# Eight turns of the first row maxima inside the projection, through two banks as a single slot

## The chip, the cores and the metric

The kernel runs on one core of a Trainium2 chip. The metric is the device time of one execution in microseconds; the median of three runs of the kernel before is 2053.7 us.

## What is computed

Two transformer-like blocks with adaptive normalisation over x of shape 4 x 1024 x 128. Block 0 is a state-space scan and a mixture of experts. Block 1 is an attention with a position bias, and then a causal attention with its own mixture. The change touches only the two attentions of block 1, each with 16 heads of size 8. Cut to the core:

```python
q = split_heads(queries @ Wq.T)            # biased attention, 4 x 16 x 1024 x 8
att = einsum('bhqd,bhkd->bhqk', q, k) / sqrt(HS)
att = softmax(att + compute_bias(rel_emb, t, t), axis=-1)
o = einsum('bhqk,bhkd->bhqd', att, v) @ Wo.T
...
q = (x @ q_w + q_b) / sqrt(HEAD)           # causal attention, same sizes
scores = where(tril, einsum('bhqd,bhkd->bhqk', q, k), neg)
ctx = einsum('bhqk,bhkd->bhqd', softmax(scores), v)
```

## The kernel before

Both attentions go through `attend`, with `causal` False and then True. Each begins with `projection`, whose engine programs (`first.sync`, `first.tensor` and so on) stand ahead of the attention's own in the same block.

**The projection** has NCH = 8 chunks of 512 tokens, two for each of the four batches. For a chunk TensorE multiplies q and k (L725, one 512-column fp32 product each) and v (L730, four 128-column products). ScalarE writes the first bf16 part of q and k (L746), VectorE forms the remainder (L780) and copies v (L786), ScalarE rounds the remainder to a second bf16 part (L751), and GpSimd leaves the third (L760). TensorE may be at most two chunks ahead of VectorE, since banks 0 to 5 are used twice in turn (L722, L723). The parts of a batch are written to memory by six stores of 256 KB, issued by SP (L708). The staging buffer holds two batches, so ScalarE waits before chunk 4 for batch 0's stores and before chunk 6 for batch 1's (L745). SP issues the twelve loads of the first unit's operands (`load_operands`, L809) after batch 1's stores, once batch 0's have landed (L712). At the end SP waits for all stores (L715), and only then issues unit 1's loads (L1082).

**The attention** has 16 units (a batch and four heads). In each unit's first pass the row maxima are found in *turns*: two matmuls into a slot of two banks (L1129) and one reduction of VectorE over both (L1225). `turn_list` makes the order of all turns. Turns 0 to 15 (biased) or 0 to 7 (causal) belong to the first half of unit 0. After two further turns comes an item that transposes the maxima (L1117), whose negated copy (L1222) SP copies into the operands as an extra row (L1056). Slots are `A_BANK + 2 * (x % 2)`, banks 0 to 3, so turn x waits for the reduction of turn x - 2 (L1124). The score pairs of the second pass (L1155) are exponentiated by ScalarE (L1261) and multiplied with the values (L1174). The first score pair waits for the row of maxima (L1148) and goes through banks 4 to 6; bank 7 sums the output.

`plan` computes, with costs written by hand, which turns stand behind which score pair. All of it is fixed when the kernel is built. Ahead of the first score pair stand BEFORE_FIRST items, 25 in the biased attention and 17 in the causal one. In the biased attention FLIPS = 12 fp32 products of 512 columns (L1186) stand among them, one behind every second turn; ScalarE copies their results back (L1241), after its last wait of the projection (L754), and the first score pair waits for the last copy.

Of the kernel before, what the change touches and what calls it, by code (L numbers as in the profile page):

```python
# [26 lines left out]
NCH = TOK // CH  # L27
# [648 lines left out]
def projection(nc, k, a):  # L676
# [25 lines left out]
    def sync(sp):  # L702
        for b in range(B):
            for n in range(3):
                for o in range(2):
                    sp.wait_ge((part1, part2, rest2)[n][o], PER * (b + 1))

                    sp.dma_start(a.qk[o, :, n if o else 2 - n, :, b * L:(b + 1) * L],  # L708
                                 parts[:, b % 2, o, n, :]).then_inc(stored[b % 2], 16)
            if b == 1:  # L710

                sp.wait_ge(stored[0], 6 * 16)  # L712
                load_operands(sp, k, a, 0, 0)
        for s in range(2):
            sp.wait_ge(stored[s], B // 2 * 6 * 16)  # L715

    def tensor(pe):
        pe.wait_ge(halved, 2)
        for i in range(NCH):
            if i >= 2:  # L720
                for o in range(2):
                    pe.wait_ge(rest1[o], i - 1)  # L722
                pe.wait_ge(v_kept, i - 1)  # L723
            for o in range(2):
                ins = nc.tensor.matmul(k.ps[:, 2 * o + i % 2, :], w[:, o, :], k.hT[:, i * CH:(i + 1) * CH],  # L725
                                       start=True, stop=True)
                ins.then_inc(done, 1)
            for j in range(4):
                t = 4 * i + j
                ins = nc.tensor.matmul(k.ps[:, 4 + i % 2, j * P:(j + 1) * P], k.hT[:, t * P:(t + 1) * P],  # L730
                                       w[:, 2, :], start=True, stop=True)
            ins.then_inc(v_done, 1)

        for o in range(2):
            pe.wait_ge(rest1[o], NCH)
        pe.wait_ge(v_kept, NCH)
# [28 lines left out]
        for o in range(2):  # L765
            pool.wait_ge(rest2[o], NCH)

    def vector(dve):
        dve.wait_ge(loaded, (4 if a.causal else 3) * 16)
        nc.vector.tensor_scalar(w[:, 0, :], w[:, 0, :], HD ** -0.5, None, ALU.mult).then_inc(halved, 1)  # L770
        nc.vector.tensor_scalar(bias[:, 0:1], bias[:, 0:1], HD ** -0.5, None, ALU.mult).then_inc(halved, 1)
        nc.vector.memset(a.v[:, :, :, HD:VA], 1.0).then_inc(ones_set, 1)
        dve.wait_ge(halved, 2)
        for i in range(NCH):
            s = i % SLOTS
            for o in range(2):
                dve.wait_ge(part1[o], i + 1)
                if i >= SLOTS:
                    dve.wait_ge(rest2[o], i - SLOTS + 1)
                nc.vector.scalar_tensor_tensor(rest[:, s, o, :], k.ps[:, 2 * o + i % 2, :], bias[:, o:o + 1],  # L780
                                               part(o, 0, i), ALU.add, ALU.subtract).then_inc(rest1[o], 1)
            dve.wait_ge(v_done, i + 1)
            out = a.v[:, 4 * i:4 * i + 4, :, 0:HD]
            src = k.ps[:, 4 + i % 2, :].rearrange("p (t h d) -> p t h d", h=H, d=HD)
            row = a.vb[:].rearrange("p (t h d) -> p t h d", t=1, d=HD).broadcast_to([P, 4, H, HD])
            nc.vector.tensor_tensor(out, src, row, ALU.add).then_inc(v_kept, 1)  # L786

    first = Core()
    first.sync, first.tensor, first.scalar, first.gpsimd, first.vector = sync, tensor, scalar, gpsimd, vector
# [23 lines left out]
def attend(nc, k, a):  # L813
# [108 lines left out]
    ITEMS = turn_list()  # L922
# [75 lines left out]
    STEPS, BEFORE_FIRST = plan()  # L998

    with ExitStack() as c:  # L1000
# [31 lines left out]
        def where(u):  # L1032
            return u // NG, u % NG

        def slot_of(x):
            return A_BANK + 2 * (x % 2)

        def bank_of(u, t):
            return (u * NB_ + t) % NBANK
# [5 lines left out]
        with nc.Block() as block:  # L1045
# [56 lines left out]

            @block.tensor
            def _(pe):
                first.tensor(pe)

                def top_turn(x):
                    u, half, t = ITEMS[x]
                    b, g = where(u)
# [11 lines left out]
                        pe.wait_ge(loads[g], (b + 1) * NLOAD)  # L1121

                    if x >= 2:
                        pe.wait_ge(a_read, x - 1)  # L1124
                    pair, i, k0, k1 = t
                    diag = causal and k0 <= i * P < k1
                    for s in range(2):
# [58 lines left out]
                    nc.tensor.matmul(k.ps[:, B_BANK + f % NBANK, :], k.cst[:, C_FLIP:C_FLIP + P],  # L1186
                                     near_flat[:, f * CH:(f + 1) * CH], start=True, stop=True).then_inc(flipped, 1)

                for x in range(BEFORE_FIRST):
                    top_turn(x)  # L1190
                    if x % 2 and x // 2 < FLIPS:
                        flip(x // 2)
                if FLIPS:
                    pe.wait_ge(near_kept, FLIPS)

# [13 lines left out]

            @block.vector  # L1210
            def _(dve):
                first.vector(dve)
                for x, (u, half, t) in enumerate(ITEMS):
                    b, g = where(u)
                    slot = slot_of(x)
                    dve.wait_ge(a_filled, x + 1)
                    if t is None:

                        if u:
                            pb, pg = where(u - 1)  # L1220
                            dve.wait_ge(mrow[pg][half], (pb + 1) * HG * 16)
                        nc.vector.tensor_scalar(negm[:, half, :], k.ps[0:HG * HB, slot, 0:P], -1.0, None, ALU.mult).then_inc(a_read, 1)  # L1222
                        continue
                    pair, i, k0, k1 = t
                    nc.vector.tensor_reduce(top[:, k0 // CH, half, :, pair, i % HB], k.ps[:, slot:slot + 2, 0:k1 - k0],  # L1225
                                            AX.X, ALU.max).then_inc(a_read, 1)
                    if x == reduced_by[u, half] and (half == 1 or not causal):

                        dve.wait_ge(a_read, x + 1)
                        nc.vector.tensor_tensor(top[:, 0, half, :, :, :], top[:, 0, half, :, :, :], top[:, 1, half, :, :, :],  # L1230
                                                ALU.max).then_inc(joined, 1)

                dve.wait_ge(few_in, (B - 1) * 16)
                nc.vector.reciprocal(few, few).then_inc(inverted, 1)
# [918 lines left out]
```

## Time and profile before

| | us |
|---|---|
| median of three runs | 2053.7 (2053.7 to 2054.04) |
| the profiled execution | 2050.28 |
| its span | 2048.6 |
| TensorE busy | 1669.4 (81%) |
| VectorE busy | 1526.2 (75%) |
| ScalarE busy | 1175.5 (57%) |
| GpSimd busy | 845.5 (41%) |
| row-maximum reductions, biased (L1225) | 588.6 in 512 |
| row-maximum reductions, causal (L1225) | 348.7 in 384 |

Times in the rows below are microseconds from the start of the span. PEclk is the clock that was granted to TensorE, 1.0 being 2.4 GHz. The biased projection begins with its first matmul at 479.06 and ends at 505, the biased attention reaches to about 1150; the causal projection's first matmul is at 1240.21, it ends at 1266, the causal attention reaches beyond 1700. The mixtures of experts stand before and after.

### The profile page before, as it was taken

The numbers are of one execution on the slowest core, as the hardware profiler recorded it, in microseconds if no ns is written. First come the engines' busy times: TensorE is split into PE (matmuls) and PEld (weight loads), VectorE is DVE, ScalarE is ACT, GpSimd is POOL, SyncE is SP. The second block draws the span as 40 slices with busy tenths as digits, with TensorE's granted clock in tenths as the row PEclk, the third lists the DMA queues.
The fourth block names the chain that finished last, engine by engine and source line by source line (L and its number), as shares of the span: only waits on it lengthen the run. The fifth ranks groups of instructions, "written<-read, shape, count | busy, mean of one in ns | idle before, by whom it ended". The sixth has DMA issues, their size and how long they took to land. (4 is left out here: it accounts for less than half of the span.)

```text
span 2048.6 us, 42003 instructions
## 1 busy us (share of the span) xinstructions
PE 1669.4 (81%) x15556; PEld 801.0 (39%) x15556; DVE 1526.2 (75%) x2697; ACT 1175.5 (57%) x2162; POOL 845.5 (41%) x1066
## 2 busy tenths in 40 slices
PE   5799999997899999999999727799999895501992
PEld 2666666664233333332333224233333332400771
DVE  4768788876899999999999377688888883650224
ACT  2322222225699898998988714487777775300332
POOL 1100000006488878878778525121212121175454
PEclk8789999998999999999999857699999998655996
DMA  2186000004111001001110035111111113111444
GB/s 81 63 136 92 0 0 0 0 0 143 34 21 37 20 22 37 20 22 30 27 22 5 20 90 154 34 34 32 36 39 39 39 24 93 53 47 53 137 134 144
DMA packets 96026, 103.06 MB, mean 50 GB/s; under 512 B 28289, under 2 KB 62801, under 8 KB 95345
## 3 DMA queue, kind: packets, MB, share of 16 engines
q1 hardware_dynamic: 91760, 92.33, 18.9%
q0 software_dynamic: 4096, 8.43, 1.2%
q8 instruction: 112, 1.84, 0.4%
q14 instruction: 58, 0.47, 0.1%
HBM read 63.65 MB, written 36.80 MB: 49 GB/s over the span
## 5 line engine op out<-in xcount | busy, mean ns | idle before, releaser
L1225 DVE TENSOR_REDUCE ba_at_top<-ps 128x2 f32<-128x1024 f32 x512 | 588.6, 1217 | 19.2 <-PE ps L1129 17.4
L1261 ACT ACTIVATE ba_at_ring<-ps 128x512 f32<-128x512 f32 x1024 | 556.8, 597 | 65.0 <-PE ps L1155 51.4
L1307 POOL TENSOR_TENSOR ba_at_ring<-ba_at_ring,rb_near 128x256 f32<-128x256 f32 (+2 forms) x640 | 482.3, 783 | 148.8 <-ACT ba_at_ring L1261 142.7
L1225 DVE TENSOR_REDUCE ca_at_top<-ps 128x2 f32<-128x1024 f32 (+3 forms) x384 | 348.7, 954 | 72.5 <-PE ps L1139 35.1
L1261 ACT ACTIVATE ca_at_ring<-ps 128x512 f32<-128x512 f32 (+1 forms) x640 | 318.7, 553 | 103.5 <-PE ps L1155 101.6
L1155 PE MATMUL ps<-qop,kop 49*128 49x512 bf16 (+3 forms) x1792 | 321.3, 367 | 37.2 <-DMA qop<-ca_at_negm 9.2
L1174 PE MATMUL ps<-ba_at_ring,ba_at_low 128*32 128x256 f32 (+1 forms) x4864 | 329.6, 358 | 12.7 <-ACT ba_at_osb L1248 9.9
L1129 PE MATMUL ps<-kop,qop 48*128 48x512 bf16 (+3 forms) x1792 | 313.9, 366 | 27.4 <-DVE ca_at_top L1225 10.0
L1297 POOL TENSOR_SCALAR_AFFINE_SELECT ca_at_ring<-ca_at_ring 128x512 f32<-128x512 f32 x128 | 79.7, 634 | 363.8 <-ACT ca_at_ring L1261 363.7
L520 ACT ACTIVATE gm_sg<-ps,gm_bias 128x512 f32<-128x512 f32 x128 | 87.9, 687 | 235.5 <-PE ps L460 235.5
L1155 PEld LDWEIGHTS ps<-qop,kop 49*128 49x128 bf16 x1792 | 81.4, 93 | 353.6 <-ACT ba_at_ring L1261 187.8
L1174 PE MATMUL ps<-ca_at_ring,ca_at_low 128*32 128x256 f32 (+1 forms) x2816 | 193.2, 356 | 13.2 <-issue 8.2
L1174 PEld LDWEIGHTS ps<-ba_at_ring,ba_at_low 128*32 128x32 f32 x4864 | 103.7, 108 | 170.5 <-issue 106.3
L604 DVE SCALAR_TENSOR_TENSOR gm_y<-ps,gm_w,gm_y 128x128 f32 (+1 forms) x512 | 144.0, 344 | 31.0 <-DVE gm_bef L377 16.9
L466 PEld LDWEIGHTS ps<-gm_w,gm_hc 128*128 128x128 f32 x1024 | 134.5, 192 | 62.6 <-issue 48.0
L652 POOL TENSOR_TENSOR gm_gated<-gm_y,row 128x512 f32 x8 | 10.1, 1265 | 350.9 <-DVE gm_y L604 350.9
L1129 PEld LDWEIGHTS ps<-kop,qop 48*128 48x128 bf16 x1792 | 95.4, 94 | 127.0 <-issue 41.6
L466 PE MATMUL ps<-gm_w,gm_hc 128*128 128x128 f32 x1024 | 135.4, 275 | 0.7 <-DVE gm_hc L592 0.7
L459 PE MATMUL ps<-hT,gm_w 128*128 (+1 forms) x256 | 133.9, 605 | 0.0
L460 PE MATMUL ps<-hT,gm_w 128*128 (+1 forms) x256 | 132.5, 599 | 0.0
L592 DVE SCALAR_TENSOR_TENSOR gm_hc<-ps,gm_bias,gm_sg 128x512 f32<-128x512 f32 x128 | 95.6, 747 | 44.6 <-ACT gm_sg L520 44.0
L1765 POOL DMA_INDIRECT expert_rows_out<-ex_eo,ex_to x64 | 61.3, 957 | 76.2 <-DVE ex_eo L1914 61.3
(316 smaller groups left out, 1724.6 us busy)
## 6 DMA issues: line engine op xcount, KB each, us to landing
cs_fc<-in_fc_w SPq DMA_DIRECT2D x32, 256.0 KB, 2.7
qk_parts<-ba_at_ring SPq DMA_DIRECT2D x24, 256.0 KB, 3.6
qop<-qk_parts SPq DMA_DIRECT2D x64, 96.0 KB
kop<-qk_parts SPq DMA_DIRECT2D x64, 96.0 KB
qk_parts<-ca_at_ring SPq DMA_DIRECT2D x24, 256.0 KB, 3.8
ex_xi<-expert_rows_in SPq DMA_DIRECT2D x16, 258.0 KB, 3.1
expert_rows_in<-gm_zero SPq DMA_DIRECT2D x1, 4096.0 KB
expert_rows_out<-gm_zero SPq DMA_DIRECT2D x1, 4096.0 KB
```

Of the source, the lines that this page charges most:

```text
L459: nc.tensor.matmul(k.ps[:, A + e % 2, :], w1[:, e, :], k.hT[:, tok], start=True, stop=True)
L460: nc.tensor.matmul(k.ps[:, C + e % 2, :], w3[:, e, :], k.hT[:, tok], start=True, stop=True).then_inc(up, 1)
L466: ins = nc.tensor.matmul(k.ps[:, O + e % 2, j * P:(j + 1) * P], hc[:, e % 2, j * P:(j + 1) * P], w2[:, e, :], start=True, stop=True)
L520: nc.scalar.activation(sg[:, e % 2, :], k.ps[:, A + e % 2, :], ACT.Silu, bias=bias[:, 0, e:e + 1]).then_inc(silu, 1)
L592: nc.vector.scalar_tensor_tensor(hc[:, e % 2, :], k.ps[:, C + e % 2, :], bias[:, 1, e:e + 1], sg[:, e % 2, :], ALU.add, ALU.mult).then_inc ...
L604: ins = nc.vector.scalar_tensor_tensor(yt, k.ps[:, O + e % 2, j * P:(j + 1) * P], w[:, t, e], yt, ALU.mult, ALU.add)
L1129: ins = nc.tensor.matmul(k.ps[:, slot + s, 0:k1 - k0], qop[rows, g, pair, i * P:(i + 1) * P], kop[rows, g, pair, k0:k1], start=True, stop= ...
L1155: ins = nc.tensor.matmul(k.ps[:, B_BANK + bank_of(u, t + s), at:at + q1 - q0], kop[rows, g, pair, i * P:(i + 1) * P], qop[rows, g, pair, q ...
L1174: ins = nc.tensor.matmul(k.ps[32 * j:32 * j + 32, O_BANK, s0 - half * CH:s1 - half * CH], vs[:, u % 2, var, i, j, :], ring[:, ring_of(u, n ...
L1225: nc.vector.tensor_reduce(top[:, k0 // CH, half, :, pair, i % HB], k.ps[:, slot:slot + 2, 0:k1 - k0], AX.X, ALU.max).then_inc(a_read, 1)
L1261: nc.scalar.activation(ring[:, ring_of(u, n) * HG + t % HG, 0:width(n)], k.ps[:, B_BANK + bank_of(u, t), 0:width(n)], ACT.Exp).then_inc(ex ...
L1307: ins = nc.gpsimd.tensor_tensor(w, w, a.near[:, u % NG * HG + j, lo - (i - 1) * P:hi - (i - 1) * P], ALU.mult)
```

## The change

SP waits for batch 0's stores and issues unit 0's operand loads ahead of batch 1's stores, not behind them. The first eight turns are moved into the projection, on TensorE and on VectorE: one behind chunk 4, two behind chunk 5, two behind chunk 6 and three behind chunk 7. They all use banks 6 and 7 as one slot, so each waits for the reduction of the turn before. Turns from 8 on keep their two slots. The flips stand behind turns 9 to 20 now, one each. Nothing in it depends on `causal`. The costs in `plan` and the order of items are left as they are.

```diff
-            if b == 1:
+            if b == 0:
 
                 sp.wait_ge(stored[0], 6 * 16)
                 load_operands(sp, k, a, 0, 0)
...
-    def tensor(pe):
+    def tensor(pe, behind):
...
             ins.then_inc(v_done, 1)
+            behind(i)
...
-    def vector(dve):
+    def vector(dve, behind):
...
             nc.vector.tensor_tensor(out, src, row, ALU.add).then_inc(v_kept, 1)
+            behind(i)
...
+        EARLY = {NCH - 4: (0,), NCH - 3: (1, 2), NCH - 2: (3, 4), NCH - 1: (5, 6, 7)}
+        NEARLY = 8
+
         def slot_of(x):
-            return A_BANK + 2 * (x % 2)
+            return 6 if x < NEARLY else A_BANK + 2 * (x % 2)
...
                     if x >= 2:
-                        pe.wait_ge(a_read, x - 1)
+                        pe.wait_ge(a_read, x if x < NEARLY else x - 1)
+                    elif x == 1:
+                        pe.wait_ge(a_read, 1)
...
-                for x in range(BEFORE_FIRST):
+                def early_turns(i):
+                    for x in EARLY.get(i, ()):
+                        top_turn(x)
+
+                first.tensor(pe, early_turns)
+                for x in range(NEARLY, BEFORE_FIRST):
                     top_turn(x)
-                    if x % 2 and x // 2 < FLIPS:
-                        flip(x // 2)
+                    if NEARLY < x <= NEARLY + FLIPS:
+                        flip(x - NEARLY - 1)
...
+                def early_reductions(i):
+                    for x in EARLY.get(i, ()):
+                        reduce_turn(x)
+
+                first.vector(dve, early_reductions)
+                for x in range(NEARLY, len(ITEMS)):
+                    reduce_turn(x)
```

`reduce_turn` is the body of the loop over ITEMS that VectorE had, made a function.

## Rows read from the trace of the kernel before

**Rows 1.** Windows, biased and causal: us, busy by engine, PEclk, DMA share, GB/s.

```profile
600.00:700.00 100.00, 95.56 (x1112) 30.68 (x1101) 97.88 (x93) 90.52 (x170) 80.79 (x107) 1.00 0.12 28
...
1400.00:1500.00 100.00, 91.01 (x1282) 37.48 (x1280) 84.39 (x104) 77.69 (x158) 21.51 (x36) 1.00 0.18 39
```

**Rows 2.** Timeline, flips and first score pair: start, us, engine, line, [idle before <-releaser].

```profile
509.48 2.04 PE L1186 MATMUL ps<-rb_near,cst 128*128 128x512 f32 x2
...
518.91 0.39 PE L1129 MATMUL ps<-kop,qop 48*128 48x512 bf16 x2 [0.49 <-DVE ba_at_top L1225]
...
520.29 0.39 PE L1129 MATMUL ps<-kop,qop 48*128 48x512 bf16 x2
...
534.44 0.39 PE L1155 MATMUL ps<-qop,kop 49*128 49x512 bf16 x2 [0.35 <-ACT rb_near L1241]
```

**Rows 3.** Timeline, causal: turns 5 to 9, unit 1's loads, row copies, first score pair.

```profile
1271.64 4.39 DVE L1225 TENSOR_REDUCE ca_at_top<-ps 128x2 f32<-128x512 f32 x5 [0.46 <-PE ps L1139]
...
1274.79 1.05 SPq L809 DMA_DIRECT2D qop<-qk_parts  x3
...
1279.17 2.58 SPq L1056 DMA_DIRECT2D qop<-ca_at_negm  x4
...
1282.81 0.60 PE L1155 MATMUL ps<-qop,kop 49*128 49x512 bf16 x2 [1.18 <-DMA qop<-ca_at_negm]
```

**Rows 4.** Timeline, biased projection: chunks 1, 5 and 7, GpSimd's third parts, turn 0.

```profile
481.78 1.88 PE L725 MATMUL ps<-hT,ba_w 128*128 128x512 f32 x4
...
485.32 0.68 DVE L786 TENSOR_TENSOR ba_v<-ps,ba_vb 128x512 f32<-128x512 f32 x1
...
492.22 1.88 PE L725 MATMUL ps<-hT,ba_w 128*128 128x512 f32 x4
...
500.20 1.05 PE L730 MATMUL ps<-ba_w,hT 128*128 128x128 f32 x8
...
501.20 6.71 POOL L760 TENSOR_TENSOR ba_at_ring<-ba_at_low,ba_at_ring 128x512 bf16<-128x512 f32 x6 [2.94 <-ACT ba_at_ring L751]
...
505.54 1.04 PE L1129 MATMUL ps<-kop,qop 48*128 48x512 bf16 x4 [4.29 <-DVE ba_v L786]
```

**Rows 5.** SP's issues in the biased projection, and the stores' landing (last line, L708).

```profile
489.03 1.20 SPq L708 DMA_DIRECT2D qk_parts<-ba_at_ring  x2
...
496.66 0.98 SPq L809 DMA_DIRECT2D qop<-qk_parts  x2
...
501.35 1.81 SPq L708 DMA_DIRECT2D qk_parts<-ba_at_ring  x3
...
516.36 1.05 SPq L809 DMA_DIRECT2D kop<-qk_parts  x3
...
DMA to landing us min/median/max: 2.8/3.3/3.8
```

**Rows 6.** Timeline, ScalarE's two stops for stores.

```profile
492.48 0.69 ACT L746 ACTIVATE ba_at_ring<-ps,ba_bias 128x512 bf16<-128x512 f32 x1 [2.14 <-DMA qk_parts<-ba_at_ring]
...
499.93 0.69 ACT L746 ACTIVATE ba_at_ring<-ps,ba_bias 128x512 bf16<-128x512 f32 x1 [2.96 <-DMA qk_parts<-ba_at_ring]
```

**Rows 7.** Waits, 480 to 515: total us, times, longest.

```profile
DVE ba_at_low L780 <- ACT ba_at_ring L746: 8.8, 13, 2.8
```

**Rows 8.** Windows (columns of rows 1): granted clock, and DMA after unit 1's loads.

```profile
504.50:504.60 0.10, 0.00 (x0) 0.00 (x0) 0.10 (x1) 0.10 (x1) 0.10 (x2) 0.64 0.95 348
...
505.50:511.30 5.80, 5.76 (x12) 1.40 (x12) 4.49 (x4) 0.00 (x0) 5.65 (x4) 0.50 1.01 345
...
519.00:520.00 1.00, 1.00 (x4) 0.31 (x3) 1.00 (x2) 0.00 (x0) 0.00 (x0) 1.00 0.08 16
...
538.00:539.00 1.00, 0.52 (x6) 0.11 (x4) 0.92 (x1) 0.95 (x2) 1.00 (x2) 0.83 0.00 0
```

**Rows 9.** Timeline, VectorE's first reductions of the biased attention.

```profile
506.19 2.36 DVE L1225 TENSOR_REDUCE ba_at_top<-ps 128x2 f32<-128x1024 f32 x2 [0.91 <-PE ps L1129]
...
511.88 13.67 DVE L1225 TENSOR_REDUCE ba_at_top<-ps 128x2 f32<-128x1024 f32 x12 [0.36 <-PE ps L1129]
```

More of the change, by code:

```diff
@@ L1104, in _ @@
             def _(pe):
-                first.tensor(pe)
                 def top_turn(x):
@@ L1211, in _, with reduce_turn @@
             def _(dve):
-                first.vector(dve)
-                for x, (u, half, t) in enumerate(ITEMS):
+                def reduce_turn(x):
+                    u, half, t = ITEMS[x]
                     b, g = where(u)
@@ L1222, in _ @@
                         nc.vector.tensor_scalar(negm[:, half, :], k.ps[0:HG * HB, slot, 0:P], -1.0, None, ALU.mult).then_inc(a_read, 1)
-                        continue
+                        return
                     pair, i, k0, k1 = t
```

## The prediction

> **What bounds the kernel now.** I read the windows first, because they say which stretch has a full engine. Across the steady part of the biased attention VectorE is busy 97.88 of 100 us, and across the causal attention TensorE is busy 91.01 of 100 [rows 1]. Both run an order that is fixed when the kernel is built, so whatever delays the first score pair of an attention delays everything behind it by the same amount. The question is only when that first score pair starts: 534.44 in the biased attention [rows 2], 1282.81 in the causal one [rows 3]. `projection` and `attend` serve both, and EARLY, NEARLY and the SP edit have no condition on `causal`, so the change acts twice.
>
> Next I read the timeline of the projection. TensorE starts chunk 5 at 492.22 without a pause after chunk 4, and turn 0 starts at 505.54, when the last value copy is done [rows 4]. SP issues batch 0's last store and batch 1's first from 489.03, and starts the 12 operand loads only at 496.66, after all of batch 1; batch 2 and 3 follow at 501.35 [rows 5]. ScalarE stops twice for stores that have not landed: 2.14 us before chunk 4 and 2.96 us before chunk 6 [rows 6]. So the projection is tied to when its stores land, and VectorE has holes in it: 8.8 us of waiting for ScalarE's parts in this stretch [rows 7].
>
> **The operand loads come earlier, but not early enough.** SP now waits for batch 0's six stores before it issues batch 1's. The last of them is issued at 489.03 and a store lands 2.8 to 3.8 us after its issue, 3.3 in the middle [rows 5]; ScalarE's own wait for the same stores ends at 492.48 [rows 6]. So SP goes on at about 492.4. Twelve loads took from 496.66 to 501.35, 4.7 us [rows 5], so the last is issued by 497.1. For its landing the nearest row is the second unit's loads: the last three are issued from 516.36 for 1.06 us, to 517.4, and the DMA share is down to 0.08 in the microsecond from 519 [rows 5, 8]. That is 1.7 us, so unit 0 has its operands at about 498.9. Bounds: 497.8 (the earliest store landing, 491.8, plus 6.0) and 500.5 (the latest, plus 7.6).
>
> EARLY puts turn 0 behind chunk 4, and turn 0 waits for all 12 loads. TensorE is in order, so chunks 5 to 7 are queued behind that wait, and behind them ScalarE, VectorE, GpSimd and the stores. TensorE would stand from 492.2 to 499.0, 6.8 us, where it worked before. This is the largest term.
>
> **The clock.** TensorE had been idle since 501.25 (the last value matmuls) [rows 4] when its granted clock fell from 1.0 to 0.5 at about 504.5, and it then ran 5.8 us at 0.5, busy 5.76 of them, before it rose [rows 8]; the two levels are 2.4 and 1.2 GHz. The new stand is twice as long, so turn 0 and chunk 5 run at 1.2 GHz. From the start of a chunk's matmuls to the end of its value copy takes 4.22 us at full clock (481.78 to 485.32 + 0.68) [rows 4]. At half clock a 512-column pair takes 2.04 us, where 1.1 is usual [rows 2], so the second projection is done at 4.0 and what follows it (activation, remainder, value copy, 2.2 us in all) ends at about 6.2. That is 2.0 us more for each cold chunk. The Trainium skill ("TensorE: Matmul & The Clock Gate", section "HAM oscillation — how this bites in real kernels") describes this pattern, a burst of matmuls, a wait for a DMA, and the next burst cold; the trace agrees in that the clock fell in the idle stretch before 505.54. Without this, the sum would be 2 us less for each projection.
>
> **One slot.** Turns 0 to 7 share banks 6 and 7, so each waits for the reduction of the one before. A reduction takes 1.18 to 1.2 us (2.36 for two) [rows 9]. From the matmul's start to the reduction's takes 0.65 at half clock (505.54 to 506.19) [rows 4, 9]; at full clock I estimate 0.45, since a pair of 512 columns then takes some 0.2 less; waking TensorE behind a VectorE instruction I put at 0.2 (505.28 to 505.54 in those rows). A serial turn is then 1.85 us against 1.14 back to back (13.67 / 12) [rows 9]. And chunk i+1 is queued behind them, so it no longer overlaps with chunk i.
>
> **The chain, biased** (VectorE unless said otherwise): turn 0 at 499.65 to 500.85. Chunk 5's matmuls from 499.9, value copy done 506.1. Turn 1 to 507.3, turn 2 to 509.1. Chunk 6's matmuls go in right behind turn 2's, 507.85, value copy done 512.1; turn 3 to 513.3, turn 4 to 515.15. Chunk 7 from 513.9, done 518.1; turn 5 to 519.3, turn 6 to 521.15, turn 7 to 523.0. Turn 8 is reduced at 523.0. Before it was at 511.88 + 4 x 1.14 = 516.44 [rows 9]: 6.6 us later, with eight turns already behind it.
>
> Batch 1's stores are issued from 497.1 on, where they ended at 496.66. Six of 0.6 us and 3.3 us of landing put them in place at about 504; ScalarE wants them for chunk 6, whose matmuls bring it there at 509. They cost nothing here, and would cost once they land 5 us later.
>
> **The flips.** Twelve flips (one 512-column fp32 product each) stood one behind every second turn. They now stand one behind every turn from 9 to 20. Turn plus flip takes 1.38 us of TensorE (518.91 to 520.29) [rows 2], VectorE wants 1.14, so TensorE sets the pace for 12 turns. Before that it has turns 5 to 8 at 0.4 us of work each in 6.6 us, and a stretch as thin as that, from 534.8 on, brought the clock down at about 538.7 [rows 8]. So the first flips run at 1.2 GHz; a flip takes 2.04 us cold [rows 2], so a turn with its flip about 2.45. Turn 9 at 523.2, turn 12 at 529.8, turn 20 at 540.8, then four turns paced by VectorE. The first score pair moves from 534.44 [rows 2] to about 545.5. **Biased: 11 us later.** Of these 2.5 are the cold flips.
>
> **The chain, causal.** The projection is the same, 761.15 us later (first matmul at 479.06 and 1240.21, as the section on the profile has them). The reductions are shorter (turns 5 to 9 took 4.39 us, with turn 8 at about 1274.4) [rows 3], so less time is moved out of the tail, and the stand of TensorE is the same. What sets the first score pair is SP: it waits for all stores, issues unit 1's loads from 1274.79, the row maxima only at 1279.17, and TensorE wakes at 1282.81 [rows 3]. Chunk 7's second remainder moves to about 1278.65; cast (0.6, as the other 512-column passes of ScalarE), GpSimd (6.71 / 6 = 1.12 [rows 4]) and landing (3.6) put the last store at 1284.0. The loads' 4.4 us and the rows' 3.64 us follow: 1292.1. **Causal: 9.3 us later.**
>
> Chunks 6 and 7 come after 3 us with one or two turns each. Whether the clock holds there no row decides; I take one cold chunk in each projection with a chance of one half, 2 x 1.0 us.
>
> **Sum.** 11 + 9.3 + 2 = 22.3. On the profiled execution, 2050.28 us (span 2048.6), that is 2072.6; the median of three runs is 3.4 above it, 2053.7, and I forecast on that: **2076 us**.
>
> **Rivals.** (a) The clock holds: loads land while TensorE still counts as busy, flips warm. Minus 2 x 2 for chunk 5, 2.5 for the flips, 2 for the halves: +13.8, 2067.5. The fall after 3.3 us of idling speaks against it [rows 8]. (b) Colder: chunks 6 and 7 both at half clock in both projections: +4 x 2 instead of +2, about 2082. (c) The stand is short: loads land by 492.2. Even then a chunk (4.22), a turn (1.2) and a serial turn (1.85) follow each other, and I get turn 8 at 515.9, 0.5 us earlier, and give 2.6 to 5 back at the flips; with some 1.4 in the causal part, +3.5 to +6, about 2058. It needs the loads nearly 7 us earlier. (d) The other side: VectorE fills its holes. It waited 8.8 us for ScalarE in the projection [rows 7]; if TensorE ran ahead there, as it does today, some 5.5 us of reductions in each projection would vanish from the tail: 2053.7 - 11 = 2043. It decides in favour of the change if turn 0 finds its operands at 492.2 and TensorE is two chunks ahead at every early turn; one slot excludes the second. That the edit moves only the order and not the first score pair would be 2054: SP's stall and TensorE's would have to fit into ScalarE's 2.96 us [rows 6], and they are 6.8.
>
> The Trainium skill ("DMA: Bandwidth & Descriptors", section "Issuing engines are not separate DMA queues") says that all queues run on the same 16 engines and that another issuing engine saves only issue time. By it, the 4.7 us of issue would be the only part of the way to 498.9 that another queue could give back; no run here shows it yet.
>
> **How the numbers follow.** Forecast 0.55, (a) 0.15, (b) 0.16, (c) 0.06, (d) 0.04, no effect 0.04. The range runs from (a) less the 2.4 us that the earliest landing gives in two projections, and some 3 us for the estimated 0.2 and 0.45 of the turns, to (b) plus 3.2 us for the latest landing: 2062 to 2086. A measurement of this kernel can tell 0.2%, 4.1 us, from no change: faster 0.04 (d), same 0.06 (no effect and a third of c), slower 0.90.
>
> **What would show it.** TensorE idle before turn 0 for 5.6 us or more, released by the DMA of kop or qop. Granted clock 0.5 over chunk 5 and over the first flips. Turn 8 reduced near 523. Turn and flip 1.38 us apart from turn 12 on. SP's loads of unit 1 in the causal part some 9 us later. Steady stretches unchanged in pace. I am wrong if chunk 5's matmuls still start by 494, or if the first score pairs come less than 5 us later each.

## The result, and the profile after

The changed kernel takes 2074.36 us, median of 4 runs (2074.17 to 2077.85), against 2053.87 for the kernel before beside it. The ratio is 1.0103 with an interval of 1.0085 to 1.0121, so it is 17 to 25 us slower. The profiled execution took 2074.19 us, its span is 2072.4.

The page's groups of instructions of the changed kernel (line, engine, operation, tiles, count | busy us, mean ns | idle us before, releaser) show that the work itself is the same. L1235 and L1134 are the reductions and the turns' matmuls.

```profile
L1235 DVE TENSOR_REDUCE ba_at_top<-ps 128x2 f32<-128x1024 f32 x512 | 589.7, 1218 | 27.1 <-PE ps L1134 25.2
...
L1134 PE MATMUL ps<-kop,qop 48*128 48x512 bf16 (+3 forms) x1792 | 313.3, 364 | 46.2 <-DMA kop<-qk_parts 15.8
```

The reductions are busy for 589.7 us, 588.6 before. New are 15.8 us in which TensorE waited for the operands of a turn. The timeline of TensorE over the biased projection shows them. L725 are the q and k products of a chunk, and the first L1134 row below is turn 0.

```profile
498.33 0.61 PE L1134 MATMUL ps<-kop,qop 48*128 48x512 bf16 x2 [8.17 <-DMA kop<-qk_parts]
498.87 3.58 PE L725 MATMUL ps<-hT,ba_w 128*128 128x512 f32 x4
...
505.84 0.61 PE L1134 MATMUL ps<-kop,qop 48*128 48x512 bf16 x2 [2.17 <-DVE ba_at_top L1235]
506.38 3.25 PE L725 MATMUL ps<-hT,ba_w 128*128 128x512 f32 x4
...
513.33 1.98 PE L725 MATMUL ps<-hT,ba_w 128*128 128x512 f32 x4
...
523.30 2.07 PE L1191 MATMUL ps<-rb_near,cst 128*128 128x512 f32 x2
...
530.27 1.13 PE L1191 MATMUL ps<-rb_near,cst 128*128 128x512 f32 x2
...
531.65 1.12 PE L1191 MATMUL ps<-rb_near,cst 128*128 128x512 f32 x2
...
545.02 0.38 PE L1160 MATMUL ps<-qop,kop 49*128 49x512 bf16 x2
```

TensorE stands 8.17 us before turn 0, computes chunks 5 and 6 with 3.58 and 3.25 us where a warm chunk takes 1.88 [rows 4], waits 2.17 us for the single slot, runs its first flips in 2.07 us, and then settles at one turn and one flip per 1.38 us (530.27 to 531.65). The windows of the same stretch give the clock (us, busy of TensorE matmuls, TensorE loads, VectorE, ScalarE, GpSimd, then PEclk, DMA share, GB/s):

```profile
495.00:496.00 1.00, 0.00 (x0) 0.00 (x0) 0.00 (x0) 0.00 (x0) 0.00 (x0) 0.65 0.65 125
496.00:498.30 2.30, 0.00 (x0) 0.00 (x0) 0.00 (x0) 0.00 (x0) 0.00 (x0) 0.50 0.95 238
498.90:502.00 3.10, 3.10 (x6) 1.48 (x5) 1.53 (x2) 1.02 (x2) 0.00 (x0) 0.50 0.87 303
...
506.40:509.00 2.60, 2.60 (x5) 1.15 (x4) 1.23 (x1) 0.51 (x1) 0.00 (x0) 0.51 0.00 0
...
523.30:527.90 4.60, 4.60 (x10) 1.15 (x8) 2.81 (x3) 0.58 (x1) 4.02 (x4) 0.50 0.53 119
```

Between 495 and 498.3 none of the five engines does anything: the whole core waits for a DMA. SP's own timeline of the changed kernel, and the causal counterparts of the rows above:

```profile
490.89 1.09 SPq L811 DMA_DIRECT2D qop<-qk_parts  x3
...
495.30 25.50 SPq L708 DMA_DIRECT2D qk_parts<-ba_at_ring  x18
```

```profile
1271.56 0.29 PE L1134 MATMUL ps<-kop,qop 48*128 48x128 bf16 x2 [7.62 <-DMA kop<-qk_parts]
...
1271.99 3.78 PE L725 MATMUL ps<-hT,ca_w 128*128 128x512 f32 x4
...
1279.14 1.98 PE L725 MATMUL ps<-hT,ca_w 128*128 128x512 f32 x4
...
1285.02 1.98 PE L725 MATMUL ps<-hT,ca_w 128*128 128x512 f32 x4
```

The last three are chunks 5 to 7: only chunk 5 is cold in the causal projection.

```profile
1295.77 1.05 SPq L811 DMA_DIRECT2D qop<-qk_parts  x3
...
1300.16 2.57 SPq L1061 DMA_DIRECT2D qop<-ca_at_negm  x4
```

```profile
1304.31 0.60 PE L1160 MATMUL ps<-qop,kop 49*128 49x512 bf16 x2 [3.46 <-DMA qop<-ca_at_negm]
```

**Where the time went.** The first score pair of the biased attention comes 68.2 us after the first projection matmul (476.85 to 545.02); before it was 55.4 (479.06 to 534.44). For the causal projection I count from chunk 1's first matmul, because chunk 0 is cold in some executions and not in others (3.14 us here, 1.98 before), whatever the kernel: 51.0 us (1253.34 to 1304.31) against 39.9 (1242.92 to 1282.81). That is +12.8 and +11.1. Together they make 23.9 us, and 23.9 us is also what lies between the two profiled executions (2074.19 and 2050.28), but that they agree so well is chance, because the rest differs too. Chunk 0 of the causal projection, up to chunk 1's first matmul, took 1.7 us more (4.39 against 2.71). The start up to the first projection matmul took 2.2 us less. From the first score pair to the last it took 1.9 us less in the biased attention (630.5 against 632.4) and 3.5 less in the causal one (433.1 against 436.6). Behind the last causal score pair it took 5.8 us more (335.0 against 329.2), in code that is the same in both; all the other kernels of this study read 332.4 to 335.8 there, so the profiled execution of the kernel before was a short one.

The table takes every kernel of the study through the same two stretches, in us from its profiled execution. "Turn 0" is the first matmul of the first turn.

| kernel | biased: to turn 0 | turn 0 to score | sum | causal: chunk 1 to turn 0 | turn 0 to score | sum |
|---|---|---|---|---|---|---|
| before | 26.5 | 28.9 | 55.4 | 24.0 | 15.9 | 39.9 |
| changed | 21.5 | 46.7 | 68.2 | 18.2 | 32.8 | 51.0 |
| e1_biased_only | 21.6 | 46.9 | 68.6 | 24.8 | 17.1 | 41.9 |
| e2_loads_early | 30.5 | 28.9 | 59.4 | 28.6 | 14.5 | 43.2 |
| e3_flips_later | 26.5 | 33.7 | 60.2 | 23.7 | 16.1 | 39.8 |
| e4_kept_warm | 21.2 | 49.1 | 70.3 | 18.0 | 32.3 | 50.3 |
| e5_all_behind_last | 22.1 | 44.4 | 66.4 | 19.3 | 27.5 | 46.8 |
| e6_rows_first | 21.1 | 47.1 | 68.2 | 19.0 | 29.7 | 48.8 |
| e7_first_turn_and_rows | 26.9 | 28.7 | 55.6 | 24.1 | 14.5 | 38.6 |
| e8_warm_throughout | 21.0 | 43.7 | 64.8 | 18.3 | 29.7 | 48.0 |
| e9_warm_into_flips | 22.6 | 41.5 | 64.0 | 18.3 | 29.9 | 48.2 |
| e10_one_chunk_later | 21.0 | 45.1 | 66.1 | 19.1 | 32.1 | 51.2 |
| e11_rows_first_alone | 27.9 | 29.1 | 57.0 | 24.1 | 14.6 | 38.7 |

The expectations below count the causal stretch from chunk 0 on, where it is 55.3 us in the changed kernel and 42.6 before. The table also gives its own error. The causal code of before, e1 and e3 is the same and reads 39.9, 41.9 and 39.8; the biased code of before and e11 is the same and reads 55.4 and 57.0. So a difference under 2 us between two kernels decides nothing unless a row shows its cause.

### The profile page after: what moved, and what is told of

The parts are those of the page before. It is cut to its first block and busy times, and to the rows that moved or that the text cites. A ratio compares the mean times of both kernels' runs of the same rounds, so it can differ in the third digit from the quotient of the medians.

```text
span 2072.4 us, 42003 instructions
## 1 busy us (share of the span) xinstructions
PE 1669.7 (81%) x15555; PEld 802.4 (39%) x15556; DVE 1528.3 (74%) x2697; ACT 1176.7 (57%) x2162; POOL 846.5 (41%) x1066
## 3 DMA queue, kind: packets, MB, share of 16 engines
q1 hardware_dynamic: 91760, 92.33, 19.1%
## 5 line engine op out<-in xcount | busy, mean ns | idle before, releaser
L1235 DVE TENSOR_REDUCE ba_at_top<-ps 128x2 f32<-128x1024 f32 x512 | 589.7, 1218 | 27.1 <-PE ps L1134 25.2
L1235 DVE TENSOR_REDUCE ca_at_top<-ps 128x2 f32<-128x1024 f32 (+3 forms) x384 | 348.9, 954 | 77.7 <-PE ps L1144 38.2
L1134 PE MATMUL ps<-kop,qop 48*128 48x512 bf16 (+3 forms) x1792 | 313.3, 364 | 46.2 <-DMA kop<-qk_parts 15.8
L1179 PE MATMUL ps<-ca_at_ring,ca_at_low 128*32 128x256 f32 (+1 forms) x2816 | 192.1, 354 | 13.2 <-issue 8.2
L1134 PEld LDWEIGHTS ps<-kop,qop 48*128 48x128 bf16 x1792 | 95.2, 94 | 146.2 <-issue 46.0
L592 DVE SCALAR_TENSOR_TENSOR gm_hc<-ps,gm_bias,gm_sg 128x512 f32<-128x512 f32 x128 | 95.6, 747 | 42.6 <-ACT gm_sg L520 42.0
```

Of the source, the lines that this page charges most:

```text
L592: nc.vector.scalar_tensor_tensor(hc[:, e % 2, :], k.ps[:, C + e % 2, :], bias[:, 1, e:e + 1], sg[:, e % 2, :], ALU.add, ALU.mult).then_inc ...
L1134: ins = nc.tensor.matmul(k.ps[:, slot + s, 0:k1 - k0], qop[rows, g, pair, i * P:(i + 1) * P], kop[rows, g, pair, k0:k1], start=True, stop= ...
L1179: ins = nc.tensor.matmul(k.ps[32 * j:32 * j + 32, O_BANK, s0 - half * CH:s1 - half * CH], vs[:, u % 2, var, i, j, :], ring[:, ring_of(u, n ...
```

## The experiments

**Only the biased attention changed.** If nothing of the causal cost hangs on the biased part, the two add up.

```diff
-            if b == 0:
+            if b == (1 if a.causal else 0):
...
-        EARLY = {NCH - 4: (0,), ...}; NEARLY = 8
+        EARLY = {} if causal else {NCH - 4: (0,), ...}; NEARLY = 0 if causal else 8
```

> The change is made in the biased attention only; the causal one is as before. My theory: the cost is paid once in each attention, about 12.8 us in the biased and 12.8 in the causal one by the two traces (first score pair against the first matmul of its projection), so this kernel stands near 2064 to 2066, half way between 2053.9 and 2074.4. Rival: the flips, which only the biased attention has, carry most of it: then it stands at 2070 or more. Rival: the biased part is hidden in VectorE's bound stretch: below 2058.

Measured: 2067.8 us, ratio 1.0061 (1.0042 to 1.0081), more than the 2064 to 2066 expected; the interval, 8.6 to 16.6 us, holds the 13.2 us by which the biased stretch is longer than before. The biased stretch is that of the changed kernel (68.6), the causal one that of before within its error (41.9). So each attention carries its own share, and the biased one is 0.0061 of 0.0103.

**SP's edit alone** on the kernel before: the operand loads ahead of batch 1's stores, every turn and flip where it was.

```diff
-            if b == 1:
+            if b == 0:
                 sp.wait_ge(stored[0], 6 * 16)
```

> The kernel before with SP's edit alone: unit 0's loads ahead of batch 1's stores, no early turns, flips where they were. My theory: batch 1's stores land some 4 us later than ScalarE wants them before chunk 6 (about 504 against 499.9), so each projection ends about 3.5 to 4 us later: 2060 to 2062. The rest of the 20 us comes from the early turns. Rival: the late stores are the whole cause: 2070 or more. Rival: the stores' delay is hidden: 2054.

Measured: 2063.4 us, ratio 1.0044 (1.0026 to 1.0061), where 2060 to 2062 were expected. The two stretches grew by 4.0 and 3.3 us; the ratio says 9.0, with an interval from 5.3 to 12.5. Turn 0 comes 4.0 us later, and the timeline of ScalarE in this kernel says why (L746 is its first pass over a chunk):

```profile
502.95 0.69 ACT L746 ACTIVATE ba_at_ring<-ps,ba_bias 128x512 bf16<-128x512 f32 x1 [6.99 <-DMA qk_parts<-ba_at_ring]
```

The wait before chunk 6 grew from 2.96 [rows 6] to 6.99 us: batch 1's stores are queued on SP behind a wait and twelve loads, and the staging buffer has no third half. A move in a queue that brings one transfer forward sends another back, here by 4.0 us. In the changed kernel itself this wait does not appear, because ScalarE is held by TensorE's stand by then.

**The flips' places alone** on the kernel before.

```diff
-                    if x % 2 and x // 2 < FLIPS:
-                        flip(x // 2)
+                    if 8 < x <= 8 + FLIPS:
+                        flip(x - 9)
```

> The kernel before with the flips behind turns 9 to 20 instead of every second turn, nothing else. My theory: twelve turns at TensorE's 1.38 us instead of VectorE's 1.14 give 2.6 to 2.9 us, and up to 2.5 more because turns 0 to 8 alone leave TensorE too idle for the full clock: 2056.5 to 2059. Rival: near 2054, if the first score pair still waits for the last flip no later than before.

Measured: 2056.32 us, ratio 1.0006 (0.9991 to 1.0021); the time alone tells nothing. The stretch does: 33.7 us from turn 0 to the first score where it was 28.9. The windows and the timeline of TensorE in this kernel:

```profile
504.00:523.00 19.00, 13.70 (x33) 3.25 (x34) 14.38 (x14) 2.33 (x5) 9.96 (x7) 0.50 0.59 179
```

```profile
513.48 0.61 PE L1129 MATMUL ps<-kop,qop 48*128 48x512 bf16 x2 [0.52 <-DVE ba_at_top L1225]
...
515.15 2.07 PE L1186 MATMUL ps<-rb_near,cst 128*128 128x512 f32 x2
```

With no flip among them, turns 0 to 8 leave TensorE 0.52 us of waiting in every 1.13, and it stays at 1.2 GHz from 504 to 523. In the kernel before, flips stood in this place, TensorE was busy 5.76 of 5.8 us, and the clock was back at 511.3 [rows 8]. So the flips did two jobs in that place: they filled waits that VectorE's pace leaves, and with them among the turns the clock came back some 12 us sooner. The stretch is 4.8 us longer; the ratio's interval ends at 4.3 us, so part of it does not reach the end. The score pairs behind it took 1.3 us less; the rest stays open.

**Spare matmuls before turn 0.** To price the cold clock, seven spare products (results unread) were put ahead of turn 0's wait.

```diff
                 def early_turns(i):
+                    if i == NCH - 4:
+                        for _ in range(7):
+                            nc.tensor.matmul(k.ps[:, 7, :], k.cst[:, C_ID:C_ID + P], k.hT[:, 0:CH],
+                                             start=True, stop=True)
```

> The changed kernel with seven 512-column fp32 matmuls into the free bank 7 ahead of turn 0's wait, about 6 us of work whose result nobody reads, in the stretch where TensorE stands. My theory: the wait for the loads ends at the same time, chunk 5 and turn 0 run at full clock (2 us less in each projection), chunk 6 perhaps too: 4 to 7 us less than the changed kernel, 2067.5 to 2070.5. Rival: the clock costs nothing since ScalarE and VectorE set the pace of a chunk: 2074. Rival: the added matmuls outlast the wait and delay turn 0: above 2074.

Measured: 2075.93 us, ratio 1.0106 (1.0084 to 1.0127), where 2067.5 to 2070.5 were expected. Timeline of TensorE in this kernel, biased and then causal (L1197 are the spare products):

```profile
489.04 6.17 PE L1197 MATMUL ps<-hT,cst 128*128 128x512 f32 x14
497.10 0.39 PE L1134 MATMUL ps<-kop,qop 48*128 48x512 bf16 x2 [1.88 <-DMA kop<-qk_parts]
497.42 3.47 PE L725 MATMUL ps<-hT,ba_w 128*128 128x512 f32 x4
...
1271.84 0.23 PE L1134 MATMUL ps<-kop,qop 48*128 48x128 bf16 x2 [1.36 <-DMA kop<-qk_parts]
...
1272.12 1.98 PE L725 MATMUL ps<-hT,ca_w 128*128 128x512 f32 x4
...
1283.62 3.27 PE L725 MATMUL ps<-hT,ca_w 128*128 128x512 f32 x4
```

In the biased part they ended 1.88 us before the operands landed. Turn 0 still ran at the full clock (0.39 us), but the clock fell during chunk 5, and the q and k products of chunks 6 and 7 took 3.66 and 3.28 us. In the causal part they ended 1.36 us before the landing, chunks 5 and 6 stayed warm (1.98 us each, where chunk 5 took 3.78 in the changed kernel), and then chunk 7 was cold (3.27 us); the stretch lost 0.7. So filling the longest wait alone moved the cold chunks or added to them, and the run could not price the clock.

**Spare matmuls in every early wait.**

```diff
+                FILL = {0: 9, 2: 2, 4: 2, 6: 2, 7: 1}
                 def early_turns(i):
                     for x in EARLY.get(i, ()):
+                        for _ in range(FILL.get(x, 0)):
+                            nc.tensor.matmul(k.ps[:, 7 if x == 0 else 4 + (i + 1) % 2, :], ..., start=True, stop=True)
                         top_turn(x)
```

> The changed kernel with spare matmuls in all of TensorE's waits between chunk 4 and turn 8 (nine ahead of turn 0, one or two ahead of turns 2, 4, 6 and 7, results unread). Seven ahead of turn 0 alone had left 1.9 us of standing, and the clock fell all the same. My theory: chunk 5 (2.0 us), chunk 6 (1.0) and the first flips (2.5) come back to full clock: 68.2 becomes 62.5 to 64.5 biased, 55.3 becomes 51 to 53.5 causal, about 2066. Rival: with the clock at 2.4 GHz the wait for ScalarE takes its place: 67 or more.

Measured: 2064.24 us, ratio 1.0044 (1.003 to 1.0058), where the changed kernel stands at 1.0103. A kernel that does strictly more work than the changed one is 10 us faster. The two stretches show 3.4 and 3.0 us of that; where the rest comes from stays open. The timeline (L1199 are the spare products) and the windows of this kernel:

```profile
490.12 7.89 PE L1199 MATMUL ps<-hT,cst 128*128 128x512 f32 x18
498.01 0.39 PE L1134 MATMUL ps<-kop,qop 48*128 48x512 bf16 x2
498.33 1.98 PE L725 MATMUL ps<-hT,ba_w 128*128 128x512 f32 x4
```

```profile
506.00:519.00 13.00, 11.04 (x43) 4.93 (x41) 9.88 (x11) 5.04 (x10) 8.50 (x7) 1.00 0.66 191
519.00:520.00 1.00, 0.60 (x3) 0.19 (x3) 1.00 (x2) 0.00 (x0) 1.00 (x1) 0.71 0.51 166
```

Turn 0 starts at the same point (21.0 us), so the 3.0 us saved behind it are the clock over chunks 5 to 7. The causal stretch is shorter by 3.0 us too, but there only chunk 5 had been cold: counted from turn 0, this kernel is 1.9 us ahead of the changed one at chunk 6's first matmul and still 1.9 at chunk 7's. The rest comes behind chunk 7 and is not the clock: SP's loads of unit 1 start 10.0 us after chunk 7's first matmul (10.8 in the changed kernel), and from the first row copy to the score it takes 3.65 us (4.15). The clock then fell within the microsecond from 519, and the first two flips took 2.07 and 2.08 us, as in the changed kernel.

**Two more spare products between turns 7 and 8.**

```diff
                 for x in range(NEARLY, BEFORE_FIRST):
+                    if x == NEARLY:
+                        for _ in range(2):
+                            nc.tensor.matmul(k.ps[:, 4, :], ..., start=True, stop=True)
                     top_turn(x)
```

> The kernel with spare matmuls in every early wait, and two more of them (about 1.1 us, results unread, into bank 4) between turns 7 and 8, where TensorE stood 1.02 us and its clock fell right after: its first three position flips then took 2.07, 2.08 and 1.71 us instead of 1.12. Theory (the cold first flips are a share of the 12.9 us of their own, owed to the clock alone): the three flips take 1.12 us each and turn 8 follows without the wait, so the stretch from the first projection matmul to the first biased score, 64.7 us there, becomes 62.0 to 62.5, and the kernel's time falls by about 2.5 us to 2061.5 to 2062. Rival (the clock falls all the same, or VectorE's reductions are late in these turns anyway): 64 to 65 us and 2064. Causal stretch: 52.3, within 1 us, by both, since no flips stand there.

Measured: 2064.34 us, ratio 1.0058 (1.0043 to 1.0073), the time of e8. Timeline and window of this kernel:

```profile
498.74 0.39 PE L1134 MATMUL ps<-kop,qop 48*128 48x512 bf16 x2 [1.51 <-DMA kop<-qk_parts]
...
521.10 1.13 PE L1191 MATMUL ps<-rb_near,cst 128*128 128x512 f32 x2
```

```profile
519.00:526.00 7.00, 6.86 (x22) 2.00 (x20) 5.98 (x6) 1.76 (x3) 5.91 (x4) 1.00 0.56 143
```

All flips are warm, and from turn 0 to the first score it takes 41.5 us instead of 43.7: 2.2 us, for 2.5 expected. The whole stretch gained only 0.8, since the operands landed 1.6 us later in this execution, so the rival's numbers came true in the time and in the stretch, and the theory's only in the flips. So the clock is 3.0 + 2.2 = 5.2 us of the biased 12.8, and with the clock held the changed kernel would still be 7.6 us longer there than the kernel before. How these 7.6 divide between the chunks queued behind the wait, the single slot and the flips' pace no run separates; no kernel here gives the early turns two slots.

**All eight turns behind chunk 7** of the changed kernel: no stand inside the projection, everything else kept.

```diff
-        EARLY = {NCH - 4: (0,), NCH - 3: (1, 2), NCH - 2: (3, 4), NCH - 1: (5, 6, 7)}
+        EARLY = {NCH - 1: (0, 1, 2, 3, 4, 5, 6, 7)}
```

> The changed kernel with all eight early turns behind chunk 7, so no chunk is queued behind a wait for the loads. Read as the time from a projection's first matmul to the first score pair (before 55.3 biased, 42.6 to 44 causal; changed kernel 68.2 and 55.3). My theory: the stand of TensorE goes, but ScalarE's longer wait for batch 1's stores comes back (4.2 biased, 3.2 causal, as with SP's edit alone), eight serial turns cost 4.5 us more than pairs of slots, and the flips 5.0: 67 to 69 biased, so no gain there, and 48 to 50 in the causal one; about 2068. Rival: the stand is the whole cost: back to 57 to 60 and 45, about 2057.

Measured: 2072.96 us, ratio 1.0092 (1.0077 to 1.0106), where about 2068 was expected. Timelines of ScalarE and of TensorE in this kernel:

```profile
502.31 0.69 ACT L747 ACTIVATE ba_at_ring<-ps,ba_bias 128x512 bf16<-128x512 f32 x1 [6.85 <-DMA qk_parts<-ba_at_ring]
```

```profile
508.95 0.61 PE L1134 MATMUL ps<-kop,qop 48*128 48x512 bf16 x2 [8.88 <-DVE ba_at_top L1235]
510.97 0.61 PE L1134 MATMUL ps<-kop,qop 48*128 48x512 bf16 x2 [1.41 <-DVE ba_at_top L1235]
```

TensorE no longer stands inside the projection; its wait is now 8.88 us before turn 1, behind all chunks. The biased stretch loses only 1.8 us, because ScalarE's 6.85 us for the stores (the wait of e2) takes its place, and the eight turns run one by one, 2.02 us each (508.95 to 510.97) where two slots gave 1.14 [rows 9]. The causal stretch lost more, 4.2 us. The time fell by 1.4 us, and not by the 6.0 of both stretches: in this profiled execution the score pairs took 3.3 and 3.2 us longer than in the changed kernel (633.8 and 436.3 us from the first to the last). The kernels of the table read 630.5 to 634.4 and 432.1 to 437.5 there, so this can be scatter; it stays open. In the biased part the stand was the largest wait but not a cost of its own size.

**The turns one chunk later.**

```diff
-        EARLY = {NCH - 4: (0,), NCH - 3: (1, 2), NCH - 2: (3, 4), NCH - 1: (5, 6, 7)}
+        EARLY = {NCH - 3: (0, 1), NCH - 2: (2, 3, 4), NCH - 1: (5, 6, 7)}
```

> The changed kernel with its early turns one chunk later: turns 0 and 1 behind chunk 5, 2 to 4 behind chunk 6, 5 to 7 behind chunk 7. Theory (the wait for the landing of unit 0's operands costs what TensorE could have computed in it): chunk 5 (about 2.9 us warm) runs inside the 8.17 us that TensorE stood, the stand shrinks to about 5 us, and both stretches lose 2.5 to 3.5 us: biased 68.2 to 65 to 66, causal 55.3 to 52 to 53; time 2069 to 2070. Rival (SyncE's twelve loads ahead of the stores hold the ring buffers, so chunk 6's copies on ScalarE wait for these stores wherever the turns stand, and set the end): biased 67.5 to 68.5, time 2073 to 2075.

Measured: 2074.19 us, ratio 1.0092 (1.0067 to 1.0117). Timeline of TensorE in this kernel:

```profile
497.38 0.61 PE L1134 MATMUL ps<-kop,qop 48*128 48x512 bf16 x2 [5.03 <-DMA kop<-qk_parts]
...
499.94 3.78 PE L725 MATMUL ps<-hT,ba_w 128*128 128x512 f32 x4
...
509.78 3.78 PE L725 MATMUL ps<-hT,ba_w 128*128 128x512 f32 x4
```

The stand shrank as forecast, 8.17 to 5.03, but chunks 6 and 7 are now cold from end to end (3.78 each, where chunk 7 took 1.98), and the gain is 2.1 us in the biased stretch (66.1, where 65 to 66 were expected) and none in the causal one (3.78 and 3.26 us for chunks 6 and 7). The time is that of the rival, but its reason does not show: before chunk 6 ScalarE waited 7.91 us for TensorE's products, not for the stores. From a chunk's first matmul to the turn behind it TensorE takes 5.4 us here, where a warm chunk takes 2.8, and that ate part of what the shorter stand gave.

**Rows of maxima first** in the causal attention of the changed kernel: the four row copies ahead of unit 1's loads.

```diff
-                load(1)
-                largest(0, 0)
+                if causal:
+                    largest(0, 0)
+                    load(1)
+                else:
+                    load(1)
+                    largest(0, 0)
```

> The changed kernel; in the causal attention SP copies the rows of maxima ahead of unit 1's loads instead of behind them. My theory: the causal first score pair waits for SP alone, so it comes earlier by the 4.4 us of the twelve issues: 55.3 becomes about 50.9, 2070. Rival: TensorE or VectorE set it: 55.3 stays.

Measured: 2075.24 us, ratio 1.0094 (1.0077 to 1.0111). Timeline of this kernel, SP and then TensorE:

```profile
1297.21 2.57 SPq L1061 DMA_DIRECT2D qop<-ca_at_negm  x4
```

```profile
1285.54 3.00 PE L725 MATMUL ps<-hT,ca_w 128*128 128x512 f32 x4
...
1302.10 0.63 PE L1164 MATMUL ps<-qop,kop 49*128 49x512 bf16 x2
```

The time, expected at 2070, did not fall. But the 3.46 us of waiting for the rows are gone: the first score pair follows the last turn's matmuls without a pause. The stretch lost 2.2, not 4.4: chunk 7 ran cold here (3.00, 1.98 in the changed kernel), and once the rows are early the turns in TensorE's order are what comes last. So SP's order is what ends last in the causal part of the changed kernel, and the chain of turns is next; the 2.2 us between them are hardly more than the table's own error.

**One turn, one more bank pair, rows first**, on the kernel before: turn 0 alone through banks 6 and 7 in the biased attention, and the causal rows ahead of the loads; **and the rows alone**.

```diff
+        EARLY = {} if causal else {NCH - 1: (0,)}
+        NEARLY = 0 if causal else 1
... and the edit of the rows as above
```

> The kernel before with two small parts: in the biased attention turn 0 alone behind chunk 7, in banks 6 and 7, with SP's order and the flips as before; in the causal attention the rows of maxima ahead of unit 1's loads. My theory: the operands have landed by 503 to 505, so turn 0 is reduced right behind the last value copy, 0.9 us earlier, and if TensorE starts before the clock falls two more gaps of 0.62 and 0.36 go: 55.3 becomes 53.4 to 54.4. In the causal part SP was busy 2.7 us past the maxima: 42.6 to 44 becomes 40 to 41.3. Together 3.5 to 4.5 us faster than before, about 2050. Rival: the loads land only with the last stores, near 505.5: no gain in the biased part.

> The kernel before with one edit: in the causal attention the four row copies of the first maxima are issued ahead of unit 1's loads. In the kernel before, the first causal score pair waited 1.18 us for these rows [rows 3]; with this edit beside another it stood right behind the sixth turn of 1024 columns, 2.5 us earlier on the same count of turns. Theory: the stretch from the first causal projection matmul to the first causal score loses 1.2 to 2.5 us, nothing gives it back, ratio 0.9988 to 0.9994 (2051.5 to 2053 us). Rival: unit 1's loads, 2.6 us later, hold the turns of unit 1 and give it back: ratio 0.9998 to 1.0005.

Measured: 2050.46 us, ratio 0.9987 (0.9973 to 1.0), and 2050.45 us, 0.9987 (0.9972 to 1.0002). Timeline of the first of the two, TensorE:

```profile
502.68 1.24 PE L1136 MATMUL ps<-kop,qop 48*128 48x512 bf16 x4 [3.76 <-DMA kop<-qk_parts]
...
1279.67 0.61 PE L1136 MATMUL ps<-kop,qop 48*128 48x512 bf16 x2 [0.25 <-DVE ca_at_top L1237]
...
1280.28 0.63 PE L1162 MATMUL ps<-qop,kop 49*128 49x512 bf16 x2
```

The causal edit moves the first score pair in both (38.6 and 38.7 us against 39.8 to 41.9), and the wait of 1.18 us [rows 3] is gone. The point estimate of 3 us is more than the stretch shows, and the intervals touch no change: it is the best kernel measured, and not shown to be faster. The early turn 0 gained nothing, as its rival said. It waited for its operands until 26.9 us after the projection's start, later than turn 0 of the kernel before (26.5), whose wait the profile puts down to the last value copy [rows 4]. With SP's old order the operands land no earlier than the projection ends, so a free pair of banks alone does not bring turn 0 forward.

## Why the prediction was right

Forecast 2076 us, range 2062 to 2086, slower at 0.90; measured 2074.36. The mechanism held in its main steps. Times below are from the first matmul of the projection, so that the two profiles compare.

**When SP goes on, and the landing.** SP's wait ended 14.0 us in (490.89), forecast 13.3. The loads landed at 21.5, forecast 19.8, with bounds at 18.7 and 21.4: the step was mis-sized by 1.7 us and fell on its upper bound. (The 6.0 and 7.6 us in these bounds stand in no row.) Of the 1.7 us, 0.7 are SP's later start, the twelve issues took 0.3 less, and the landing took 1.3 more. I had taken the landing from the end of unit 1's loads, 1.7 us with no stores behind them [rows 8], and used 1.8. Here batch 1's stores follow at once on the same engines: the last load is issued by 495.3 and turn 0 starts at 498.33, 3.1 us, with a DMA share of 0.95. The Trainium skill ("DMA: Bandwidth & Descriptors", section "Issuing engines are not separate DMA queues") says that all issuing engines share the same 16 DMA engines. Here the loads and the stores both come from SP, so the share of 0.95 says only that together they fill these engines. Whether loads issued by another engine's queue would have landed earlier no run here shows.

**The stand** was forecast at 6.8 us and is 8.17, 7.62 in the causal part; the excess is that of the landing. That it is the largest term needs correcting. It is the largest wait, but e5 took it out of the projection and got 1.8 us back in the biased stretch and 4.2 in the causal one, because the stores behind the loads are late and the eight turns then run one by one. The prediction held that the late stores cost nothing; that is true only as long as the stand hides them.

**The clock.** Chunk 5 ran at 1.2 GHz, 5.7 us from its first matmul to the end of its value copy (6.2 forecast). I had put a chance of one half on a second cold chunk: chunk 6 took 5.35, that is 1.1 more than a warm one, and chunk 7 4.33. In sum 15.4 us for the three, 15.6 forecast. This agreement is partly luck: the second cold chunk, which I had counted half, did come here (and did not in the causal projection), and a cold chunk cost 1.5 and 1.1 us where I had priced it at 2.0, so the two errors cancelled. The whole of the clock's share, chunks and flips, was 5.5 us per biased projection in my sum (2.0 + 1.0 + 2.5) and 5.2 by e8 and e9. In the causal one it was 3.0 in the sum and 1.9 by e8, since no second chunk was cold there. The Trainium skill ("TensorE: Matmul & The Clock Gate", section "HAM oscillation — how this bites in real kernels") describes the pattern of a burst, a wait for a DMA and a cold burst. The windows agree: PEclk is 0.65 in the microsecond from 495, after TensorE had stood since 490.16 (498.33 - 8.17), and 0.50 from 496 on.

**One slot.** A serial turn was forecast at 1.85 us. Turn 5 to 6 took 1.80 (517.57 to 519.37) and 6 to 7 2.02. From the landing to turn 8's reduction I had 24.1 us, 25.1 with the half chance, and it took 24.2.

**The flips.** Turn 8 to the first score pair: 22.5 forecast (523.0 to 545.5), 22.5 measured (522.55 to 545.02). Turn 8 was reduced 45.7 us after the first matmul, forecast 43.9, late by the landing. The pitch is 1.38 and the cold flips take 2.07, both as forecast. e3 shows the same edit alone at +4.8 us against the 2.6 + 2.5 of the sum.

**Causal.** SP is what ends last there, as forecast, with 4.4 us of loads and 4.15 us from the first row copy to the score (3.64 forecast). The sum said +9.3, 10.3 with the half chance; the stretch grew by 11.1. Counted from chunk 1, SP's loads of unit 1 came 10.6 us later than before (42.4 against 31.9), forecast 9.2, and the way from the first row copy to the score took 0.5 more. e6 confirms the place: with the rows first the wait disappears.

**The whole.** The sum on the profiled executions was +22.3, and these differ by 23.9; the medians differ by 20.5. The forecast from the median, 2053.7 + 22.3, was 1.6 us too high, within the 3.4 us by which the profiled execution of the kernel before lay under its median. That the forecast came within 2 us is partly luck too: both stretches grew more than the sum said (12.8 against 12.0, 11.1 against 10.3), the medians less, and the scatter between executions of one kernel is larger than that.

**The rivals.** (a) A clock that holds was priced at 8.5 us less than the forecast; by e8 and e9 it is worth 7.1 in the two stretches (5.2 and 1.9), but it did not hold. (b) and (c) did not occur; e10 came near (b), with chunks 6 and 7 cold in both projections. (d), VectorE filling its holes, is refuted by the table: turn 0 did come 5.0 us earlier, and the first score came 17.8 us later behind it. In the causal part the same 5.8 us earlier became 16.9 later.

## What to carry to other kernels

Work moved into an earlier phase of in-order engines must find its operands there: ask when they land, and what is queued on every engine and DMA queue behind the wait. An order edit of a DMA queue is a trade (here turn 0's operands 5 us earlier, against 4 us more of waiting for the stores), so price both sides. Small dense work such as the flips may be what keeps TensorE's clock up between thin steps, so see what the granted clock does before it is moved.

## What the runs showed that was not expected

- Spare products that fill TensorE's waits made the changed kernel 10 us faster (2064.24 against 2074.36), with 15 us of added products in each projection (7.89 + 3 x 1.98 + 1.13 in the biased one).
- With turns alone, busy 0.61 us in every 1.13, TensorE stayed at 1.2 GHz, and it was still there 8 us into the dense flips, until 523 (e3). In the kernel before it rose after 5.8 us, busy for 5.76 of them [rows 8].
- A wait of 1.88 us behind 6.17 us of dense work was followed by a fall during the next chunk (e4); one of 1.51 us behind 7.89 us was not (e9), nor was one of 1.36 us behind 6.17 us in e4's causal part. These few waits give no threshold.
- The twelve operand loads took 3.1 us to land behind their last issue with the stores following them. In the six kernels whose turn 0 waited for them with SP's new order (the changed one, e1, e4, e6, e9, e10) they were there 21.0 to 22.6 us after the projection's start.
- The same causal code took 39.8, 39.9 and 41.9 us to its first score in three kernels, and the q and k products of chunk 0 took 1.98 or 3.1 to 3.5 us, whatever the kernel.
